# Early projections spaced by their splits, gates and first values behind the first maxima

**Profile.** How to read it: one execution, slowest core, us unless ns; L and a number is a source line. 1 busy time by engine, 2 the same in 40 slices (tenths; PEclk the granted TensorE clock), 3 DMA queues, 4 the chain that set the end, 5 groups by cost and what they waited for, 6 DMA issues and landing times.

```text
span 322.2 us, 6333 instructions; the slowest of 8 cores (319.5 to 322.2 us)
## 1 busy us (share of the span) xinstructions
PE 284.5 (88%) x2099; PEld 129.1 (40%) x2099; DVE 247.7 (77%) x776; ACT 202.4 (63%) x419; POOL 121.1 (38%) x159
## 2 busy tenths in 40 slices
PE   0699886798887999999999998999999999999995
PEld 0677644253333245324334323333232324465553
DVE  6846781989999988897497999999999985150582
ACT  1033470538873964978578788888888886856311
POOL 8320251156741453814033203353140301877231
PEclk9999995889999999999999999999999999999999
DMA  5918699662222200670342714222201000214101
GB/s 122 296 62 244 141 270 328 163 138 79 71 78 68 69 1 0 205 188 22 115 135 82 186 50 134 66 73 75 80 18 36 20 34 18 70 32 132 67 2 65
DMA packets 33021, 32.52 MB, mean 101 GB/s; under 512 B 6876, under 2 KB 28636, under 8 KB 32988
## 3 DMA queue, kind: packets, MB, share of 16 engines
q1 hardware_dynamic: 32988, 32.11, 33.8%
HBM read 19.40 MB, written 12.44 MB: 99 GB/s over the span
## 4 chain that ended last, share of the span: by engine, by line
PE 53%; DVE 18%; ACT 8%; DMA 7%; issue 6%; SPq 6%; POOL 1%; ACTq 0%; DVEq 0%
PE ps_out L621 16%; PE ps_exp L590 11%; PE ps_max L671 9%; DVE scratch L1052 7%; ACT probs L896 7%; PE ps_max L571 5%; DVE mx_low L1059 4%; DMA xa<-in_x 3%; PE ps_exp L662 3%; DVE c_exp L1214 2%; PE ps_out L818 2%; SPq L512 2%; DMA qk_parts<-parts 2%; SPq L419 1%; PE ps_exp L694 1%
## 5 line engine op out<-in xcount | busy, mean ns | idle before, releaser
L896 ACT ACTIVATE probs<-ps_exp 128x512 f32<-128x512 f32 (+2 forms) x320 | 154.6, 562 | 33.7 <-PE ps_exp L590 32.4
L1052 DVE CUSTOM_DVE_ANT_0 scratch<-ps_max,causal 128x128 bf16<-128x128 f32 (+3 forms) x256 | 109.4, 483 | 10.1 <-PE ps_max L571 9.9
L590 PE MATMUL ps_exp<-q_stack,k_stack 64*128 64x512 f16 (+3 forms) x384 | 86.5, 329 | 5.6 <-ACT probs L896 3.9
L1293 POOL TENSOR_SCALAR_AFFINE_SELECT probs<-probs 128x512 f32<-128x512 f32 x64 | 40.4, 638 | 107.8 <-ACT probs L896 107.3
L1059 DVE TENSOR_REDUCE mx_low<-ps_max 128x2 f32<-128x1024 f32 x64 | 75.8, 1213 | 4.7 <-PE ps_max L571 4.7
L621 PE MATMUL ps_out<-probs,v_ones 128*32 128x512 f32 (+3 forms) x768 | 77.8, 489 | 0.7 <-ACT o_raw L910 0.2
L571 PE MATMUL ps_max<-k_stack,q_stack 62*128 62x512 f16 (+3 forms) x384 | 64.3, 331 | 7.9 <-DVE mx L1052 4.6
L590 PEld LDWEIGHTS ps_exp<-q_stack,k_stack 64*128 64x128 f16 x384 | 26.2, 94 | 74.0 <-ACT probs L896 57.5
L1139 DVE TENSOR_TENSOR xres<-ps_max,xres 128x512 f32<-128x512 f32 x16 | 11.1, 692 | 33.9 <-PE ps_max L671 33.7
L571 PEld LDWEIGHTS ps_max<-k_stack,q_stack 62*128 62x128 f16 x384 | 19.2, 94 | 36.7 <-DVE mx L1052 14.3
L621 PEld LDWEIGHTS ps_out<-probs,v_ones 128*32 128x32 f32 x768 | 17.3, 108 | 22.9 <-issue 12.4
(11 more groups left out here) (116 smaller groups left out, 283.2 us busy)
## 6 DMA issues: line engine op xcount, KB each, us to landing
qk_parts<-parts SPq DMA_DIRECT2D x16, 256.0 KB, 3.4
outputs<-o_raw SPq DMA_DIRECT2D x15, 256.0 KB, 2.1
q_stack<-qk_parts SPq DMA_DIRECT2D x16, 192.0 KB, 3.7
k_stack<-qk_parts SPq DMA_DIRECT2D x16, 192.0 KB, 4.3
xa<-in_x SPq DMA_DIRECT2D x4, 512.0 KB, 8.0
qk_parts<-parts SPq DMA_DIRECT2D x16, 128.0 KB, 3.6
w<-in_w SPq DMA_DIRECT2D x2, 1024.0 KB, 12.8
xres<-in_x SPq DMA_DIRECT2D x4, 512.0 KB, 5.7
```

The lines of the kernel that those rows point to most:

```text
L590: last = nc.tensor.matmul(act_bank("E", i)[:, at:at + width], k_stack[rows, 4 * b + g, e, P * j:P * j + P], q_stack[rows, p % Q_RING, e, H ...
L896: nc.scalar.activation(probs[:, n % RING, at:4:2, 0:width] if heads > 1 else probs[:, n % RING, at, 0:width], act_bank("E", i)[:, 0:heads ...
L1052: ins = nc.vector.tensor_tensor_reduce(scratch[:, first // 2, x, at:at + width], ps_max[:, first + x, at:at + width], causal[:, HALF - wid ...
L1293: nc.gpsimd.affine_select(out=v, in_=v, compare_op=ALU.is_ge, fill=0.0, base=0, pattern=[[0, 4], [1, P]], channel_multiplier=-1).then_inc( ...
```

**Starting point.**

| what | value |
|---|---|
| time, median of 2 runs | 329.48 us (326.69 to 332.26) |
| profiled execution, its own time | 323.89 us |
| span of its slowest core | 322.2 us |
| spans of the cores | 319.5 to 322.2 us |
| PE, DVE busy | 284.5 us (88%), 247.7 us (77%) |
| ACT, POOL busy | 202.4 us (63%), 121.1 us (38%) |
| mean granted TensorE clock, slowest core | 0.984 |

**Task.**

```python
mod = (_silu(L0_c) @ L0_wmod).reshape(L0_c.shape[0], 6, 1, -1)
sa, ca, ga, sb, cb, gb = (mod[:, 0], mod[:, 1], mod[:, 2], mod[:, 3], mod[:, 4], mod[:, 5])
ga = (2 * (ga >= 0) - 1) * jnp.maximum(jnp.abs(ga), 0.25)
gb = (2 * (gb >= 0) - 1) * jnp.maximum(jnp.abs(gb), 0.25)
h = _layernorm(x, axis=-1) * (1 + ca) + sa
x = x + ga * _L0_attn_ref(h, L0_attn_WQ, L0_attn_WK, L0_attn_WV, L0_attn_WO)
h = _layernorm(x, axis=-1) * (1 + cb) + sb
x = x + gb * _L0_ffn_ref(h, L0_ffn_W1, L0_ffn_b1, L0_ffn_W2, L0_ffn_b2)
```

```python
scores = jnp.einsum('bhqd,bhkd->bhqk', Q, K) / jnp.sqrt(jnp.float32(dk))
scores = jnp.where(causal, scores, NEG)
m = jnp.max(scores, axis=-1, keepdims=True)
e = jnp.exp(scores - m)
attn = e / jnp.sum(e, axis=-1, keepdims=True)
out = jnp.einsum('bhqk,bhkd->bhqd', attn, V)
```

**Change tried.** An early chunk of projections now waits for the split of the one before. The two gates and the first values are issued behind the first two units of maxima instead of ahead of them, and both gates go to banks 0 and 2 of `ps_exp`, where one of them had a bank of `ps_max`. The first users of those banks wait for the gates' copies accordingly. In the lines added to `gate`, `early_low` counts the chunks that VectorE has split.

```diff
--- before.py
+++ after.py
@@ -312,7 +312,7 @@
             return ps_max[:, 3, :] if norm == 0 else dve_bank("m", 1)
 
         def gate_bank(b):
-            return (ps_max[:, 2, :], ps_exp[:, 0, :])[b]
+            return ps_exp[:, 2 * b, :]
 
         STEPS_OF_TOKENS = (6, 8)
 
@@ -537,12 +537,10 @@
                 s = ACT_SLOT[job, item]
                 if s >= E_RING:
                     pe.wait_ge(act_read, s - E_RING + 1)
-                elif s == 0:
-                    pe.wait_ge(gate_copied, B)
                 elif s == 1:
                     pe.wait_ge(v_ev, 1)
                 else:
-                    pe.wait_ge(early_low, 3)
+                    pe.wait_ge(gate_copied, s // 2 + 1)
 
             def take_dve_banks(job, item):
                 s = DVE_SLOT[job, item]
@@ -551,7 +549,6 @@
                 elif s == 0:
                     pe.wait_ge(aT_ev, 2)
                 else:
-                    pe.wait_ge(gate_copied, 1)
                     pe.wait_ge(mod_ev, 1)
 
             def rows_of(x, rows):
@@ -643,7 +640,11 @@
 
             def project_early(i):
                 m, oh = i % 2, i // 2
-                pe.wait_ge(aT_ev, 2)
+                if i == 0:
+                    pe.wait_ge(aT_ev, 2)
+                else:
+
+                    pe.wait_ge(early_low, i)
                 for cols in (half_rows(0), half_rows(1)):
                     for dh in range(DH):
                         last = nc.tensor.matmul(qk_bank(i)[:, cols], w_whole[:, m, dh, P * oh:P * oh + P],
@@ -785,9 +786,10 @@
             def gate(b):
 
                 bank = gate_bank(b)
-                if b > 0:
-
-                    pe.wait_ge(early_low, 1)
+                if b == 0:
+                    pe.wait_ge(modb_loaded, 16)
+                    pe.wait_ge(rep_done, 1)
+                pe.wait_ge(early_low, 2 * b + 1)
                 for i, which in enumerate((2, 5)):
                     for dh in range(DH):
                         last = nc.tensor.matmul(bank[:, D * i:D * i + D], c_rep[:, dh, b, :],
@@ -832,14 +834,13 @@
             pe.wait_ge(qkw_loaded, 32)
             for i in range(EARLY_CHUNKS):
                 project_early(i)
-            pe.wait_ge(modb_loaded, 16)
-            pe.wait_ge(rep_done, 1)
-            gate(0)
-            gate(1)
-            for t in range(2):
-                project_v(0, t)
-
-            for job, item, piece in PE_JOBS:
+            for at, (job, item, piece) in enumerate(PE_JOBS):
+                if at == M_RING:
+
+                    gate(0)
+                    gate(1)
+                    for t in range(2):
+                        project_v(0, t)
                 if job == "M":
                     scores_for_max(item, (0, 1))
                 elif job == "N":
```

**Estimate beforehand.** TensorE bounds the stretch up to 31 us, transfers rule from 47 us, VectorE and TensorE bound later work. Tokens 1.7 us late and TensorE some 3.3 give 1.7 to 3.4, say 2.5 us: 329.5 us, range 325.5 to 334.

**After the run.** New time over old: 1.0062, so slower.

Over 32 runs the changed kernel took 328.06 us in the median (326.36 to 359.09). The kernel before took 332.40 us in the median of 31 runs, but twenty of them, at 332.14 us and more, were disturbed, and all comparisons here use the undisturbed runs, of which it has eleven, at 324.47 to 326.87 us. Their ratio is 1.0062, with a 95% interval of 1.0042 to 1.0082: by this comparison the change makes the kernel slower by 0.62%, about 2.0 us. When the changed kernel was timed again, against 28 other runs of the kernel before, it gave 1.0032 (0.9998 to 1.0066), about 1 us. The sign is the same, and the size is uncertain within these intervals.

The account below looks back on a forecast made before the run.

Parts of the forecast that it names:

- the wait for the weights: TensorE's idle time before the feed-forward product: absorbs 3.75 us of the lateness, unless the weights too are later.
- part returned by the clock: Feed-forward product: part of TensorE's lateness returns if a shorter idle stretch keeps the clock up in 3.78 us of products.
- the last addition: End of the forecast: a cost of 1.7 to 3.4 us, say 2.5, nearly 1%, giving 329.5 us.
- TensorE arrives 3.3 us late: Behind the wait for the weights: TensorE some 3.3 us late, later work bound by VectorE and TensorE without room.
- The gaps: TensorE before the first maxima: three gaps of 1.6 us and about 2.2 more at the k stack, about 7 us.
- The moved gates: Two gates and the values, about 1.8 us each, still owed by TensorE after the first maxima.
- The tokens: Next tokens in the in-order queue: an estimated 1.7 us later through the stores of chunks 2 and 3, delaying VectorE.
- The way to the other side: Feed-forward product at full clock, gates leaving the early stretch at no price to the tokens: about 2 us faster, 325 us.

**Why the prediction came out as it did.**

**What it said.** It forecast TensorE about 7 us late in the stretch up to 31 us, 3.75 us of that lost again in the wait for the weights, part returned by the clock, and a net cost of 1.7 to 3.4 us, say 2.5 us, hence 329.5 us. Measured was a cost of 0.62% (0.42 to 0.82%), 2.0 us, and 0.32% (-0.02 to 0.66%) when the same kernel was timed again. The changed kernel took 328.06 us.

**What failed.** Two steps did. The first is the last addition. A time of 329.5 us with a cost of 2.5 us stands on a base of 327 us, which the prediction never stated, while the median of before that it had was 329.48 us. Set against that, the time forecast no change, and the kernel became slower. The base itself was a fair one: later runs of the kernel before have medians of 327.09 and 327.02 us. The second is the step that TensorE arrives 3.3 us late behind the weights' wait and that later work has no room to give this back. With the gates and first values moved and the spacing left out, TensorE was 7.8 us late at the next transposes and 6.6 us late at the feed-forward product, more than was foreseen, and the time was 1.0009 (0.9985 to 1.0033) of before, 0.3 us. So that step was too dear, and that the net cost came near 2.5 us in the first comparison is luck: the part that was to bring most of it brought next to none.

**The main cause.** By the runs it is the spacing of the early chunks. Each chunk waits until ScalarE and VectorE have split the one before, which leaves TensorE idle for 1.40 us three times. The second chunk's store, the load of the k stack and the first maxima come later: the maxima at 31.6 us instead of 29.7 us in the median of the cores, and all of TensorE's work that was moved behind them comes after them. With the spacing taken out, the loss was gone within noise, in two sets of runs: 1.0009 (0.9985 to 1.0033) and 1.0011 (0.9980 to 1.0042). Timed beside each other, the changed kernel took 328.31 us and the one without the spacing 327.12 us, 1.2 us less. The spacing put alone into the kernel before cost 0.27% (0.01 to 0.52%). Most of these intervals overlap, so the split of the loss is no finer than that. How the spacing reaches the end is not shown: it delays the chunks' stores and loads and makes TensorE late at once, and no run had late stores without late products. In the changed kernel it also went with a second stretch at the lower clock.

**The gaps.** Foreseen were three of 1.6 us and 2.2 us more at the stack, about 7 us. They were 1.40 us three times, and the wait for the stack grew from 0.44 to 2.21 us, which makes 6.0 us more on the slowest cores. Near enough, but the next transposes started 8.5 us later there (8.0 us in the medians), since the gates were slower too.

**The moved gates.** Their price was foreseen as part of one common lateness, at about 1.8 us each. They took 5.38 us for the two on the slowest core, against 3.72 us at the higher clock. Four of the eight cores lost 1.3 to 1.7 us there, and the same four another 1.6 us in projections behind. This was missed. With the gaps filled by dummy products all cores ran both stretches at the higher clock, and the kernel was still at 1.0062 (1.0027 to 1.0098). Its times scattered, and on its two slowest cores VectorE waited 2.85 and 2.41 us for the next tokens, so this does not show that the lower clock was free in the changed kernel; it shows that taking it away did not bring the time down.

**What is taken up.** The wait for the weights, 3.75 us, was named as what takes up lateness; it vanished as foreseen, and the products behind it took 1.89 instead of 3.78 us. The second reserve was not counted: VectorE's own wait for the next tokens, 3.8 us in the median of the cores before and 0.1 us after. With 33 dummy products put ahead of the next tokens' transposes, in the kernel before, TensorE was 7.8 us late there and only 0.4 us late at the third piece of the feed-forward product. The time was 1.0032 (0.9997 to 1.0068), so a price of up to 0.7% for this lateness is not excluded. With the gates moved and no spacing the third piece was still about 2 us late, and the time hardly longer; where the rest was made up was not followed.

**The tokens.** They were foreseen to be late by 1.7 us with the queue and to set the lower bound of the cost. Their issue moved by 0.8 us (44.9 to 45.7 us, medians). VectorE came later than they did on half of the cores and waited 0.3 to 1.9 us for them on the others. With the tokens issued 9.6 us sooner, the changed kernel did not change: 1.0027 against 1.0032 beside it. No run shows the 1.7 us as a price of the tokens in the changed kernel.

**The way to the other side.** The clock did return in the feed-forward product, as that sentence had it, but the gates were not free of a lower clock, and the time did not fall.

**What to carry to other kernels.**

A wait that is added early is worth what the slack behind it leaves: list every wait up to the first stretch where an engine is full, for each engine, before pricing it. Here moving two gates and the first values made TensorE 7.8 us late and cost 0.1% (-0.2 to 0.4%), while spacing the chunks cost about a microsecond. A forecast of a few tenths of a per cent must name its base, since the median of two runs can lie further from the typical time than the change does. And one comparison is not enough for its size: the same kernel measured 0.62% and 0.32%.

**What the runs showed of the hardware.**

Keeping the clock up did not shorten this kernel. The Trainium skill (TensorE: Matmul & The Clock Gate, HAM oscillation) tells, for products with few rows, how waits for transfers bring the lower clock back and advises to arrange the work so that TensorE stays warm. The traces agree on the first part: 5.38 us against 3.72 us for the same 16 products, without and with dummy products in the gaps ahead of them. The agreement is not complete, since four cores had the same gaps without dummy products and took 3.72 us all the same.

A core's mean granted clock and its span go together within one kernel, but the clock does not rank kernels. Over 32 executions of the changed kernel, with eight cores each, the 112 spans at a clock of 0.984 were 325.1 us in the mean and the 29 at 0.994 were 321.0 us. Without the spacing 57 spans had a clock of 0.979, lower than either, and were 323.8 us in the mean.

Cores of one execution differ by more than the change. In the kernel before, the feed-forward product began at 43.9 us on one core and at 51.5 us on another, with 0 and 4.4 us of waiting for the same weights. The slowest core was another one in most executions, and what held it up differed from trace to trace, so one core's chain can show a path but not its price.
